# First-half state sums of two heads in one matmul per chunk, and a VectorE copy into the scan's columns

**Profiler page.** How to read it: one execution, slowest core, us unless ns; L and a number is a source line. 1 busy time by engine, 2 the same in 40 slices (tenths; PEclk the granted TensorE clock), 3 DMA queues, 4 the chain that set the end, 5 groups by cost and what they waited for, 6 DMA issues and landing times.

```text
span 2432.3 us, 37054 instructions; the slowest of 8 cores (2416.2 to 2432.3 us)
## 1 busy us (share of the span) xinstructions
PE 2332.2 (96%) x12852; PEld 1136.3 (47%) x12852; DVE 1428.3 (59%) x2247; ACT 1034.2 (43%) x998; POOL 85.5 (4%) x165
## 2 busy tenths in 40 slices
PE   4799999999999999899999999999989999999998
PEld 1354555555555555344444444444434444444443
DVE  0676887887878875335576666621126666662223
ACT  0466666666666662002634343532214343434220
POOL 1000000000000000000000000000000000000000
PEclk8899999999999999899999999999999999999999
DMA  9434243343343345845555454567764444448433
GB/s 149 74 91 87 79 100 97 79 110 87 82 115 79 97 100 109 209 74 121 149 90 87 87 87 87 87 131 151 153 138 87 87 87 87 87 87 207 88 70 139
DMA packets 62260, 256.04 MB, mean 105 GB/s; under 512 B 7040, under 2 KB 15680, under 8 KB 40448
## 3 DMA queue, kind: packets, MB, share of 16 engines
q0 software_dynamic: 29712, 160.80, 37.5%
q1 hardware_dynamic: 32368, 92.87, 11.8%
HBM read 388.95 MB, written 25.49 MB: 170 GB/s over the span
## 4 chain that ended last, share of the span: by engine, by line
PE 87%; DMA 7%; DVE 3%; ACT 2%; issue 1%; SPq 0%; DVEq 0%; POOL 0%; ACTq 0%; POOLq 0%
PE pb L504 26%; PE pb L315 24%; PE pb L566 12%; PE pw L566 4%; PE pw L504 4%; PE pb L453 4%; DMA space<-x_tok 2%; PE pw L361 2%; DMA space<-x_q 2%; PE pb L579 1%; PE pb L498 1%; PE pw L345 1%; PE pw L453 1%; DMA space<-a_dram 1%; PE pb L332 1%
## 5 line engine op out<-in xcount | busy, mean ns | idle before, releaser
L315 PE MATMUL pb<-space 128*128 128x512 bf16 (+1 forms) x3184 | 708.3, 379 | 2.8 <-DMA space<-wip 2.8
L504 PE MATMUL pb<-space 128*128 128x512 f16 x2976 | 655.2, 380 | 7.8 <-ACT space L1237 7.8
L1216 ACT ACTIVATE space<-space 128x4096 f16<-128x4096 bf16 x96 | 345.8, 3606 | 434.8 <-DMA space<-wd 234.3
L315 PEld LDWEIGHTS pb<-space 128*128 128x128 bf16 x3184 | 304.0, 98 | 352.6 <-issue 7.5
L504 PEld LDWEIGHTS pb<-space 128*128 128x128 f16 x2976 | 291.7, 98 | 360.9 <-issue 11.4
L566 PE MATMUL pb<-space 128*128 128x512 f16 x1536 | 336.6, 379 | 0.0
L660 DVE SCALAR_TENSOR_TENSOR space<-space 128x1024 f32<-128x1024 bf16 x201 | 257.9, 1283 | 14.5
L1224 ACT ACTIVATE space<-space 128x512 f16<-128x512 f32 x128 | 80.6, 630 | 431.9 <-DVE space L883 431.9
L566 PEld LDWEIGHTS pb<-space 128*128 128x128 f16 x1536 | 150.3, 98 | 181.2
L1038 DVE SCALAR_TENSOR_TENSOR space<-pw,space 128x512 f32<-128x512 f32 x16 | 12.0, 751 | 251.1 <-PE pw L566 250.4
L453 PE MATMUL pb<-space 128*128 128x512 bf16 x624 | 140.7, 385 | 12.0 <-DVE space L830 11.6
(11 more groups left out here) (170 smaller groups left out, 2256.9 us busy)
## 6 DMA issues: line engine op xcount, KB each, us to landing
space<-wgu POOLq DMA_DIRECT2D x64, 1024.0 KB, 9.3
space<-wip POOLq DMA_DIRECT2D x33, 1024.0 KB, 9.3
space<-a_dram SPq DMA_DIRECT2D x64, 512.0 KB, 6.2
space<-wd POOLq DMA_DIRECT2D x32, 1024.0 KB, 9.7
space<-wop POOLq DMA_DIRECT2D x16, 1024.0 KB, 8.5
space<-x_q POOLq DMA_DIRECT2D x4, 2048.0 KB, 49.1
space<-dec_dram SPq DMA_DIRECT2D x32, 256.0 KB, 4.2
space<-x_tok SPq DMA_DIRECT2D x8, 1024.0 KB, 39.0
```

The costliest lines, as they stand in the source:

```text
L315: mm = te.matmul(out[:, 0:n], wv[:, k, lo:lo + 128], x_f[:, k, t0:t0 + n], start=(k == 0), stop=(k == NKC - 1))
L504: mm = te.matmul(bank[:, :], lhs[:, k, off:off + 128], rhs[:, k, :], start=(start and k == 0), stop=(stop and k == 7), skip_group_check=no ...
L1216: se.sign(slot_f16[slot_of(n)], slot_bf[slot_of(n)]).then_inc(wsign.mark(n), 1)
```

**Old kernel.**

| quantity | value |
|---|---|
| time, median of 3 | 2436.57 us (2430.39 to 2437.37) |
| profiled execution, its own time | 2433.79 us |
| its span on the slowest core | 2432.3 us |
| TensorE busy | 2332.2 us, 96% |
| VectorE busy | 1428.3 us, 59% |
| ScalarE busy | 1034.2 us, 43% |
| chain that ended last, TensorE's share | 87% |
| granted clock, slowest core | 0.984 |

**Reference program.**

```python
def step(state, inp):
    xt, Bt, Ct, dtt = inp
    dA = jnp.exp(dtt * A)
    state = state * dA[..., None, None] + (dtt[..., None] * xt)[..., None] * Bt[:, :, None, :]
    y = jnp.einsum('bhdn,bhn->bhd', state, Ct)
    return (state, y)
...
ys = scan(step, zeros, (hs, B, C, dt))
y = ys + D * hs
y = y * silu(gate)
y = y * rsqrt(mean(y * y) + eps) * norm_weight
return y @ out_proj_w.T
```

**Change tried.** The 16 matmuls of 64 columns that sum the first half (8 for each head) become 8 of 128 columns, for both heads at once. Their result lies in bank 3, columns 0 to 127, where the first half's transposes lay until VectorE read them. VectorE copies the 128 columns to every eighth column of `pw` before its scan. Bank 3's next writers wait for that copy.

```diff
     a_out, dec_out, dec_in = dsig("a_out"), dsig("dec_out"), dsig("dec_in")
     decr_v = sig("decr_v")
     abc_in = [dsig("abc_in0"), dsig("abc_in1")]
-    st_mm, scan_v = sig("st_mm"), sig("scan_v")
+    st_mm, first_v, scan_v = sig("st_mm"), sig("first_v"), sig("scan_v")
     exp_s, clamp_v, mixw_v = sig("exp_s"), sig("clamp_v"), sig("mixw_v")
     y_mm, y_v, sq_s, sq_mm = sig("y_mm"), sig("y_v"), sig("sq_s"), sig("sq_mm")
     g_mm, g_v = sig("g_mm"), sig("g_v")
@@ -327,6 +327,8 @@
                     t.wait_ge(tr_s, b - 1)
                 before = b - 1 if b else "B"
                 t.wait_ge(tr_v, before, part)
+                if b and part == 0:
+                    t.wait_ge(first_v, b - 1)
             dst = pb[3 + part][:, :].bitcast(BF16)
             for c in range(8):
                 mm = te.transpose(dst[:, c * 128:(c + 1) * 128], src[:, c * 128:(c + 1) * 128], identb)
@@ -340,10 +342,10 @@
             else:
                 t.wait_ge(g_v, 1)
                 t.wait_ge(dt_v, "wcol")
+            for c in range(8):
+                te.matmul(pb[3][:, 0:128], bt_t[0][:, c * 128:(c + 1) * 128], xw_p[:, c * 128:(c + 1) * 128],
+                          start=(c == 0), stop=(c == 7))
             for j in range(2):
-                for c in range(8):
-                    te.matmul(pb[5 + j][:, 0:512:8], bt_t[0][:, c * 128:(c + 1) * 128],
-                              xw_p[:, c * 128 + j * 64:c * 128 + (j + 1) * 64], start=(c == 0), stop=(c == 7))
                 for c in range(7):
                     mm = te.matmul(pb[5 + j][:, c + 1:512:8], bt_t[1][:, c * 128:(c + 1) * 128],
                                    xw_m[:, c * 128 + j * 64:c * 128 + (j + 1) * 64], start=True, stop=True)
@@ -446,7 +448,7 @@
             elif u == 0 and tt < 3:
                 t.wait_ge(proj_ev, groups[-3 + (tt - len(groups)) % 3])
             elif u == 0 and tt < 5:
-                t.wait_ge(*((tr_v, 31, 0) if tt == 3 else (tr_s, 31)))
+                t.wait_ge(*((first_v, 31) if tt == 3 else (tr_s, 31)))
             elif u == 0:
                 t.wait_ge(*((y_v, 31, "y1", 1) if tt < 7 else (rs_v, 0)))
             for k in range(8):
@@ -706,6 +708,8 @@
             v.wait_ge(dec_in, b)
             if b:
                 v.wait_ge(y_mm, b - 1, 1)
+            ve.tensor_copy(pw[:, 0:1024:8], pb[3][:, 0:128]).then_inc(first_v.mark(b), 1)
+            v.wait_ge(first_v, b)
             ve.tensor_tensor_scan(s_all, dec_x, pw[:, :], 0.0, ALU.mult, ALU.add).then_inc(scan_v.mark(b), 1)
 
         def gated(b):
```

**Estimate beforehand.** The prediction took TensorE to bound the mixer: 0.39 us less per block, 12.5 us over 32 blocks, with VectorE's copy hidden, gave 2424 us, range 2415 to 2434.

**Outcome.** The kernel now needs 2.0% more time.

| | before | after |
|---|---|---|
| time, median | 2436.97 us | 2484.24 us |
| ratio, 95% interval | | 1.0196 (1.0164 to 1.0228) |
| span of the slowest core, profiled | 2432.3 us | 2482.6 us |
| mean distance from one scan's end to the next, all cores | 25.79 us | 27.04 us |
| such blocks of 28 us or more, of 240 | 6 | 70 |

The kernel became 2% slower; 0.5% faster was forecast. In some executions the cores of one die ran at a lower granted clock than the others; all times and ratios here, those of the experiments too, leave such executions out. The distances are read off VectorE's timeline in the one execution that was profiled, from the end of each scan to the end of the next: the first 30 of the 31 distances on each of the 8 cores.

The account below looks back on a forecast made before the run.

Parts of the forecast that it names:

- TensorE's saving: Mixer, first-half sums: 8 matmuls of 128 columns for 16 of 64 take 0.39 us less per block, 12.5 us over 32.
- The copy's cost on VectorE: Ahead of the scan: the 128x128 copy costs VectorE 0.4 to 0.5 us per block, 13 to 16 us in all.
- the new waits on bank 3 are met long before: Bank 3 in the mixer: the new waits are met long before, with no time given for them.
- TensorE alone bounds the mixer: Mixer, 500 to 900 us: projection matmuls show no idle time before them, so shortening TensorE's stream should shorten the span.
- the copy hides in VectorE's idle time of 2.45 us: VectorE before the second weighing: 2.45 us idle in the block should hide the copy's 0.4 to 0.5 us.
- The rival that was named: Most of the mixer: VectorE's loop sets the period, nothing gained, 0.45 us copy paid 32 times, 2451 us; chance of slower 0.05.

**Why the prediction was wrong.**

The forecast was 2424 us, faster by 0.5%; the kernel took 2484.24 us against 2436.97, ratio 1.0196.

- **TensorE's saving, forecast as 0.39 us a block: right.** Sixteen matmuls of 64 columns became 8 of 128. The state matmuls ran from 707.97 to 709.62 us before, 1.65 us; undisturbed, in the changed kernel with reordered loads, they ran from 719.64 to 720.86, 1.22 us. The saving is 0.43 us.
- **The copy's cost on VectorE, forecast as 0.4 to 0.5 us: right.** The copy takes 0.29 us, the scan starts 0.39 us after the copy's start, and the shortest distance between two scans grew from 25.04 to 25.44 us.
- **That the new waits on bank 3 are met long before: right.** In the profiled execution no transpose waited for the copy, on any core.
- **That TensorE alone bounds the mixer: this step failed.** It was concluded from the projection matmuls, which had no idle time before them. That shows that TensorE didn't wait, not how far the next loop was from making it wait. The next loop runs from a scan's end over the loads from `a_dram`, ScalarE's exponentials and `plain_x`, VectorE's second weighing and convolution to the next scan. Its shortest turn was 25.04 us, TensorE's 25.63 us (the steady distance between scans on the cores that hardly vary), and on the slowest core late loads held the exponentials up 27 times in 32 blocks, by 1.0 us on average, on top. The margin was about nil. With the matmuls alone changed, the time stayed the same (ratio 1.001, 0.999 to 1.0031), where the forecast's gain would have given 0.995.
- **That the copy hides in VectorE's idle time of 2.45 us: this step failed too.** That idle time ended with ScalarE's `plain_x`, and ScalarE had before that waited for a load which SyncE issues only after the previous scan. The idle time lay inside the loop; it was no room for work put between the weighing and the scan. With the copy alone added the kernel took 0.64% more.
- **The rival that was named, VectorE's loop sets the period and the copy is paid 32 times, 2451 us: right in kind, too small.** It had the second loop, but not its path over the loads, and priced it as 32 times the copy. It had no term for what a faster TensorE triggers.

**The main cause.** As TensorE got faster and the scan later, the weight load of 1 MB, released by TensorE's last G group of a block, moved from mostly 3 to 4.4 us after the scan's end down to 0.8 us. There it is issued between the two loads of 512 KB from `a_dram` (the decay exponents), which the scan has just released and on which the next block hangs. In a block of that kind the `a_dram` loads took 8.7 us from issue to landing, in the next one, with the weight load 2.5 us after the scan's end, 4.8; ScalarE's second exponential started 12.05 us after the scan's end and not within 9 us, and TensorE stood 3.86 us before the state matmuls. Blocks of 28 us or more went from 6 to 70 of 240, and 51 of the 70 had the weight load at 0.8 or 0.9 us. All 68 blocks with it there took 28.9 us on average, the 90 with it at 2 to 3 us 26.0. After such a block the time from the scan's end to the weight load is mostly back at 2.2 to 3.6 us, shrinks again, and the next collision comes a few blocks later.

Four runs show it. With the weight load held back until the second `a_dram` load had landed, and nothing else changed, the changed kernel was 0.45% slower than the kernel before and no longer 1.96%, so some 36 of the 47 us hang on when the weight load goes out. The same wait in the kernel before was worth 0.1%. With the weight load only some 0.9 us later, the changed kernel was 1.08% slower. With the `a_dram` loads issued ahead of the wait on the scan, the changed kernel took 2425.73 us (one execution; 2431.9 for the kernel before on that chip) and had no block of 28 us, though the weight load still went out 0.85 us after the scan. Some 11 us of the loss were left with the load held back. A part is the longer loop, 25.44 us at best for 25.04; another is the last full block, 28.6 us on average for 25.3 before, where the first weight load of the output projection, not held back, was issued 0.8 or 0.9 us after the scan's end on all cores. How the 11 us divide wasn't settled.

The trace of the kernel before held the warning. Over the whole run, ScalarE's exponentials had these waits on its slowest core (us in total, times):

```profile
  DMA space<-a_dram: 28.2, 27
```

27 times in 32 blocks an engine that wasn't the busiest stood waiting for a load released by the previous block's scan. And on the same core the fourth and fifth scans were 29.8 us apart, with the weight load 1.7 us after the scan's end and the second `a_dram` load landed after 12.7 us: a collision of the same kind, in a stretch that the prediction didn't look at.

What stays open: why the cost grows so steeply when the weight load moves from 1.7 to 0.8 us after the scan's end. The trace shows a part. In the block with 8.7 us, 0.36 of the 1.31 MB of that queue were left 6 us after the scan's end and took almost 5 us more beside 0.88 MB of the weight load; in the block with 4.8 us nothing was left after 6 us. By the packets' share of the DMA engines' time in those 5 us, a packet of the weight load took 0.60 us and one of the other queue 0.14 (estimates). But the queue was behind before that: 5 us after the scan's end it had moved 0.70 MB, and 1.20 in the other block, with one packet of the core's own weight load gone. What slowed it there isn't shown, and loads of the neighbouring cores weren't tested. That the weight load stands ahead of the second `a_dram` load fits the order of issue (the pair goes out 0.55 to 1.35 us after the scan's end), but no run moved the order without moving the time. The copy's own share in the run with the copy alone (0.64%) wasn't separated from its collisions either.

**What to carry to other kernels.**

Zero idle time on the busiest engine says that it sets the pace, not by how much. Before work is moved between engines, follow each wait that recurs in nearly every block back around until it comes to itself, add up that loop, and compare its shortest turn with the engine's. An engine's idle time inside such a loop is no room for new work. And ask for each large load what releases it and which smaller load, released by another engine, is then in flight: put the one that the next block hangs on ahead, by issuing it before waits that it doesn't need.

**What the runs showed of the hardware.**

- Two loads of 512 KB took 8.7 us until landing with a load of 1 MB of another queue issued between them, and 4.8 us in the next block, with it issued 2.5 us after the scan's end (8.1 and 5.9 us on average over all cores); some 0.9 us of delay for the large one took the mean block of that kind from 28.9 to 26.1 us. The Trainium skill says in DMA: Bandwidth & Descriptors, Issuing engines are not separate DMA queues, that loads of different issuing engines run on the same 16 DMA engines and interleave; the trace agrees: in 5 us that both queues shared, 0.88 MB of the one and 0.36 MB of the other moved.
- A step of a weight load of 128 by 128 and a matmul took 53 ns with 64 columns and about 56 with 128 in this kernel, so that half the matmuls took about half the time.
- Behind a wait of TensorE of 3.86 us the granted clock was 0.51 over 3.5 us, in the main the lower of its two levels (1.2 GHz), and 1.00 before and behind; 16 projection matmuls took 4.81 us for 3.63.
